# Attention and mixture-of-experts block: the row of score maxima made by VectorE and four small transfers

**Trace summary.** One profiled execution on the slowest core, in us unless ns is written; L12 is line 12 of the kernel. 1 busy time (PEld: TensorE's weight loads), 2 busy tenths in 40 slices (PEclk: granted clock), 3 DMA queues, 4 the chain that ended last, 5 costly groups with the idle time before them and its releaser, 6 DMA issues. The chain is left out here.

```text
span 1323.2 us, 23142 instructions
## 1 busy us (share of the span) xinstructions
PE 1219.2 (92%) x8526; PEld 916.0 (69%) x8526; DVE 786.7 (59%) x1648; ACT 685.4 (52%) x952; POOL 361.5 (27%) x266
## 2 busy tenths in 40 slices
PE   6799999999999999999999999999768585999994
PEld 5667777777777777777777777665447474888884
DVE  5276776767677667766766776777275122444442
ACT  4436666666666756666766666555533111222321
POOL 4411122232422322432232332121027500323322
PEclk9979999999999999999999999999979787999998
DMA  6764557687667767567876566755093249333333
GB/s 191 240 162 119 137 135 188 212 221 203 173 200 216 208 210 227 175 194 215 216 206 186 163 180 187 189 141 138 9 379 127 101 150 382 61 53 53 51 55 84
DMA packets 160733, 222.84 MB, mean 168 GB/s; under 512 B 65312, under 2 KB 132264, under 8 KB 160560
## 3 DMA queue, kind: packets, MB, share of 16 engines
q1 hardware_dynamic: 147536, 193.75, 50.8%
q0 software_dynamic: 8656, 14.63, 5.4%
q10 hardware_dynamic: 4432, 12.98, 2.6%
HBM read 129.63 MB, written 93.58 MB: 169 GB/s over the span
## 5 line engine op out<-in xcount | busy, mean ns | idle before, releaser
L537 DVE TENSOR_REDUCE mx<-side 128x1 f32<-128x400 f32 (+1 forms) x1024 | 535.3, 570 | 145.5 <-PE side L389 136.5
L432 ACT ACTIVATE prob<-st 128x1024 f32<-128x1024 f32 (+1 forms) x416 | 411.4, 1022 | 183.3 <-PE st L410 182.3
L389 PE MATMUL side<-kst,qst 96*128 96x400 f32 (+1 forms) x1024 | 329.3, 381 | 6.5 <-ACT fc L469 2.5
L410 PE MATMUL st<-qst,kst 97*128 97x512 f32 (+1 forms) x832 | 265.1, 402 | 6.0 <-ACT prob L432 3.4
L389 PEld LDWEIGHTS side<-kst,qst 96*128 96x128 f32 x1024 | 189.8, 189 | 115.7 <-issue 38.1
L422 PE MATMUL acc<-prob,v 128*32 128x256 f32 (+1 forms) x3328 | 206.0, 383 | 0.0
L410 PEld LDWEIGHTS st<-qst,kst 97*128 97x128 f32 (+1 forms) x832 | 148.0, 186 | 19.2 <-ACT prob L432 8.9
L569 POOL TENSOR_TENSOR clo<-raw,chi 128x768 fp32r<-128x768 f32 (+1 forms) x32 | 60.9, 1903 | 358.0 <-ACT chi L463 358.0
L422 PEld LDWEIGHTS acc<-prob,v 128*32 128x32 f32 (+1 forms) x3328 | 95.2, 109 | 78.5 <-issue 22.6
L575 POOL TENSOR_TENSOR flo<-fc,fhi 128x768 fp32r<-128x768 f32 (+1 forms) x32 | 61.1, 1909 | 214.9 <-ACT fhi L476 214.9
L1359 POOL DMA_INDIRECT token_sums<-yg,xg x39 | 60.9, 1561 | 197.2 <-DVE yg L1521 171.9
(11 more groups left out here) (187 smaller groups left out, 1650.7 us busy)
## 6 DMA issues: line engine op xcount, KB each, us to landing
kst<-parts_at SPq DMA_DIRECT2D x90, 400.2 KB, 5.8
parts_at<-parts SPq DMA_DIRECT2D x48, 384.0 KB, 6.6
w_at<-piece_hi SPq DMA_DIRECT2D x27, 512.0 KB, 6.6
w_at<-piece SPq DMA_DIRECT2D x27, 512.0 KB, 5.9
v<-v_at SPq DMA_DIRECT2D x32, 408.0 KB
wall<-w_at SPq DMA_DIRECT2D x8, 1536.0 KB, 20.1
wall<-w_at ACTq DMA_DIRECT2D x8, 1536.0 KB, 18.0
raw<-ctx_t SPq DMA_DIRECT2D x24, 384.0 KB, 5.3
```

What stands on the lines that cost most here:

```text
L389: pe.matmul(side[u.bank][:, 0:w], t.qst[0:96, pair, col * P:(col + 1) * P], t.kst[0:96, pair, o:o + w], start=True, stop=True).then_inc(si ...
L410: mm = pe.matmul(into[0:rows, i * 2 * NQ:(i + 1) * 2 * NQ], t.kst[0:97, GP * g + i, s * P:s * P + rows], t.qst[0:97, GP * g + i, :], start ...
L432: act.activation(prob[0:rows, s, :], st[(KT * g + s) % 2][0:rows, :], ACT.Exp, scale=float(DH) ** -0.5).then_inc(exp_done, 1)
L537: dve.tensor_reduce(mx[:, p % 2, hq, r:r + 1], side[u.bank][:, 0:RANGES[r][1]], AX.X, ALU.max)\
```

**Starting point.**

- time, median of 3 runs: 1323.2 us (1322.46 to 1326.41)
- profiled execution, its own time: 1325.27 us
- span of its trace: 1323.2 us
- busy over the span: TensorE, VectorE, ScalarE, GpSimd: 1219.2, 786.7, 685.4, 361.5 us
- from 100 to 930 us (830 us of attention): TensorE, VectorE, ScalarE: 823.5, 588.0, 537.3 us
- granted TensorE clock, 100 to 930 us: 1.00
- DMA share, 100 to 930 us: 0.66
- `mxr` reduction, turn (matmul), `mrow` copy, issue of the row's transfer: x32, each: 0.186, 0.273, 0.267, 0.651 us

**Task.**

```python
sup = relu(sup_feat @ W_fc.T + b_fc)                  # 1601 context rows, 256 wide
ref = relu(layernorm(x) @ W_fc.T + b_fc)              # 256 tokens
q = (ref @ W_q.T + b_q).reshape(bs, N1, 16, 16)
k = (sup @ W_k.T + b_k).reshape(bs, -1, 16, 16)
aff = einsum('bqhd,bkhd->bhqk', q, k) / sqrt(16)
p = softmax(aff, axis=-1)                             # needs the maximum over k for each q, h
out_h = einsum('bhqk,bkf->bhqf', p, sup)
attn = ... out_h with W_v ... + b_v
x = x + ref + attn
x = x + moe_ffn(layernorm(x))                         # 8 experts, top 2, and a shared one
```

**Modification.** VectorE transposes `mxr` (now 128 x 32, of which 8 columns are used) in blocks of 32 by 32 into `mrow`. Block i (partitions 32i to 32i+7) holds the maxima of queries 32i to 32i+31 for the eight columns, and one transfer for each block puts it into row 96, in pieces of 32 elements. The copy that negated them is gone, so the row in `kst` is filled with -1 in place of 1. The item `tm` becomes `max`, which takes no bank and only counts the scores ahead of it; the first `st` matmul waits for four transfers.

```diff
-    ["1 xp", "S", "1 xres", "V 2", "V 3", "V 4", "V 5", "tm", "S"],
+    ["1 xp", "S", "1 xres", "V 2", "V 3", "V 4", "V 5", "max", "S"],
...
-NO_BANK = ("chi", "fhi", "xchi", "V", "prev", "accout")
+NO_BANK = ("max", "chi", "fhi", "xchi", "V", "prev", "accout")
...
-PRE += [("S", 1, AHEAD - 3), ("S", 1, AHEAD - 2), ("tm", 0, 0), ("S", 1, AHEAD - 1)]
+PRE += [("S", 1, n) for n in range(AHEAD - 3, AHEAD)]
...
-        mxr = sb("mxr", [P, GQ], F32)
-        mrow = sb("mrow", [GQ, P], F32R)
+        mxr = sb("mxr", [P, 32], F32R)
+        mrow = sb("mrow", [P, 32], F32)
...
-        def pe_turn_max(pe, u, p):
-            pe.wait_ge(mx_done, p + 1)
-            bank_free(pe, u)
-            pe.transpose(side[u.bank][0:GQ, 0:P], mxr[:, :], t.ident[:, :]).then_inc(side_full, 1)
...
-                pe.wait_ge(row_in, 16 * (p + 1))
+                pe.wait_ge(row_in, 64 * (p + 1))
...
-        def act_max_row(act, u, p):
-            unit_full(act, u)
-            after(act, row_in, 16 * p)
-            act.activation(mrow[:, :], side[u.bank][0:GQ, 0:P], ACT.Copy, scale=-1.0)\
-               .then_inc(side_free[u.bank], 1)
...
-            dve.tensor_reduce(mxr[:, :], mx[:, p % 2, :, :], AX.X, ALU.max).then_inc(mx_done, 1)
+            dve.tensor_reduce(mxr[:, 0:GQ], mx[:, p % 2, :, :], AX.X, ALU.max).then_inc(mx_done, 1)
+            dve.wait_ge(mx_done, p + 1)
+            after(dve, row_in, 64 * p)
+            dve.transpose(mrow[:, :], mxr[:, :].bitcast(F32)).then_inc(mx_turned, 1)
...
-        def sp_max_row(sp, u, g):
-            unit_out(sp, u)
-            sp.dma_start(t.qst[96:97, GP * g:GP * (g + 1), :].rearrange("p a n -> p (a n)").bitcast(F32),
-                         mrow[:, :].bitcast(F32)).then_inc(row_in, 16)
+        def sp_max_row(sp, p, g):
+
+            sp.wait_ge(mx_turned, p + 1)
+            row = t.qst[96:97, GP * g:GP * (g + 1), :].rearrange("p a n -> p (a n)").bitcast(F32)
+            for i in range(P // 32):
+                sp.dma_start(row.rearrange("p (h i c) -> p h i c", i=P // 32, c=32)[:, :, i, :],
+                             mrow[32 * i:32 * i + GQ, :]).then_inc(row_in, 16)
...
-                dve.memset(t.ones, 1.0).then_inc(ones_done, 1)
+                dve.memset(t.ones, -1.0).then_inc(ones_done, 1)
+                dve.memset(mxr[:, :].bitcast(F32), 0.0).then_inc(ones_done, 1)
```

More of the change, by code:

```diff
@@ L79 @@
 ORDER = [x for step in STEP for x in step]
-AHEAD = ORDER[ORDER.index("tm"):].count("S")
+AHEAD = ORDER[ORDER.index("max"):].count("S")
 def phase_items():
@@ L111, in active @@
         return p + 5 < PHASES
-    if kind in ("S1", "tm"):
+    if kind in ("S1", "max"):
         return p + 1 < PHASES
@@ L173 @@
 UNITS = BODY_AT[2, 0, "p", 0] - BODY_AT[1, 0, "p", 0]
-assert UNITS % BANKS == 0, UNITS
 LOOP_TO = 6
@@ L257, in attention @@
         mx_done = sem("mx_done")
+        mx_turned = sem("mx_turned")
         st_full = sem("st_full")
@@ L761, in _ @@
                 sp_load_x(sp, 1, before_unit(("xres", 0, 0)))
-                sp_max_row(sp, before_unit(("tm", 0, 0)), 0)
+                sp_max_row(sp, 0, 0)
                 def body(b, at):
@@ L793, in body @@
                         if last + 1 < PHASES:
-                            sp_max_row(sp, body_unit(b, at, g, "tm", 0), behind(b, g, 1)[1])
+                            sp_max_row(sp, p + 1, behind(b, g, 1)[1])
                 batches(sp, body)
@@ L881, in _ @@
                         act_val(act, before_unit((kind, q, arg)), b, c, arg)
-                    elif kind == "tm":
-                        act_max_row(act, before_unit((kind, q, arg)), 0)
                 act.wait_ge(rest_var, 1)
@@ L911, in body @@
                                     act_val(act, body_unit(b, at, g, kind, arg), *behind(b, g, 5), arg)
-                                elif kind == "tm":
-                                    act_max_row(act, body_unit(b, at, g, kind, arg), p + 1)
                 batches(act, body)
@@ L1014, in _ @@
                         pe_score(pe, before_unit((kind, q, arg)), q, arg)
-                    elif kind == "tm":
-                        pe_turn_max(pe, before_unit((kind, q, arg)), 0)
                 pe.wait_ge(ones_in, 16)
@@ L1048, in body @@
                                     pe_score(pe, body_unit(b, at, g, kind, arg), ahead[1], arg)
-                                elif kind == "tm":
-                                    pe_turn_max(pe, body_unit(b, at, g, kind, arg), p + 1)
                                 elif kind == "out":
```

**Estimate beforehand.** TensorE was taken to bound attention. Added waits for the row of 11 us, less 4.5 us TensorE gets back, made 6 us slower, rounded down to about 4 us because some waits are made up: 1327 us, range 1317 to 1341.

**After the run.** Run time went up by 1.0%.

The changed kernel takes 1337.55 us (median of 10 runs, 1334.22 to 1344.1) against 1324.82 us (10 runs, 1319.8 to 1326.71) for the kernel before on the same chips: ratio 1.0105, 95% interval 1.0086 to 1.0125. It is 13 us slower.

What follows compares the result with a forecast made beforehand.

Steps and rivals of the forecast that it cites:

- slower by over 0.3%: Whole kernel: the likeliest of three outcomes at 0.47, against 0.33 for within 0.3% and 0.2 for faster by over 0.3%.
- TensorE bounds attention, so only its waits count: Attention, 100 to 930 us: TensorE busy 823.5 of 830 us; VectorE, ScalarE or queue work is free until TensorE waits.
- TensorE gets back 4.5 us: TensorE in attention: under 0.1 us per ordinary group, 0.3 us per late group; 0.5 to 0.6 us for each of 8 batches.
- The estimate of 0.3 us for a late group: Late group: TensorE's weight load waits 0.59 us for the maxima, about 0.4 us also counted as issue time; gain 0.3 us.
- An ordinary group waits 0 to 0.4 us, 0.2 on average: Ordinary group: row there at 170.7 to 171.3, perhaps 0.4 later, against a first matmul at 171.41.
- the 1.6 to 2.15 us assumed: Ordinary group: maxima end at 167.00, fourth transfer issued at 168.6 to 169.15, at 0.46 to 0.65 us of queue each.
- the 2.1 us that transfers of 256 KB had shown: Landing of the row's fourth transfer: 2.1 us, the shortest landing in the table of transfers.
- A late group waits 0.3 to 1.2 us, 0.8 on average: Late group, one in four: maxima end at 139.94, row there at 143.7 to 144.6, TensorE wants it at 143.4.
- per batch that is three times 0.2 and once 0.8, so 1.4 us: TensorE's added waits for the row, three ordinary groups and one late per batch: 11 us in all.

**Why the kernel became slower, and what the prediction had right.**

The forecast was 1327 us (range 1317 to 1341), slower by over 0.3% as the likeliest outcome. The kernel before takes 1324.8 us and the changed one 1337.6 us, 1.05% more. The direction held, and so did the general mechanism, a later row for which TensorE waits. The size was 13 us where about 4 were expected, and most of it arose in places that the forecast had not looked at. That the time still fell within the range is in part luck: its upper end came from waits of up to 0.4 us in every ordinary group and 1.2 us in every late one (the one in four in which VectorE is behind with the maxima). Away from GpSimd's fill and the ends of attention, the ordinary ones did not wait at all, and the late ones waited 0.36 us, one excepted.

**The main cause** is that the row of maxima reaches `qst` later, because four transfers are issued one behind the other where there was one, and TensorE, which has no slack in attention, waits for it: 15.3 us against 2.5 us. The queue needs 2.70 us for the four in place of 0.65 us. That TensorE and ScalarE drop out of the chain starts it 1.1 us sooner, less than the 2.05 us that the issue adds. Cutting the transfer of the old kernel in four and changing nothing else made it 1.8% slower, 1353.6 us, with a wait in every group. In two kernels with the same work on VectorE and the same pieces of 512 bytes, four transfers cost 8.5 us over one (1339.8 against 1331.3 us). The Trainium skill ("DMA: Bandwidth & Descriptors", section "Issuing engines are not separate DMA queues") says that the sequencer's time to start a transfer is usually small beside the transfer itself. For transfers as small as these it is not: one issue takes 0.635 us of the 1.7 us from its start to the landing, and the four together take 2.70 us.

**TensorE bounds attention, so only its waits count: right.** Groups in which the row is in time are as long as before, to within 0.1 us (one is 0.26 us longer), though VectorE has 0.21 us more and ScalarE 0.27 us less to do in each.

**TensorE gets back 4.5 us: wrong, nothing of it is left in the sum.** In ordinary groups the turn's matmul had cost nothing that shows: the interval of an ordinary group is 26.68 us after and 26.69 us before. In the late groups TensorE no longer waited 0.59 us for the maxima, but then 0.36 us for the row, and 0.28 us for a bank that the residual's sum still held; in the three late groups that no fill touches in either kernel, the interval changed by +0.05, +0.07 and +0.04 us. (The estimate of 0.3 us for a late group was also loose: 0.59 less 0.4 is 0.2.)

**An ordinary group waits 0 to 0.4 us, 0.2 on average: wrong, it waits not at all where no fill interferes.** The last issue began 2.34 us after the maxima, later than the 1.6 to 2.15 us assumed, but the undisturbed landing was 1.7 us after it, faster than the 2.1 us that transfers of 256 KB had shown. The row was complete 4.0 us after the maxima, and the first weight load wanted it at 4.4.

**A late group waits 0.3 to 1.2 us, 0.8 on average: the mechanism right, the size at the lower end.** The weight load waits 0.36 us in the three late groups without a fill, and 1.55 us in a fourth, of which more below.

**What the sum lacked is where the time went.** It took the landing of a transfer as a constant, with at most 0.4 us on top. In six groups GpSimd's fill of `slot_x`, 387 KB on another queue, is issued 1.7 us after the maxima. The old row had started ahead of it; the last of the new transfers has not, and in the group read closely the row lands 3.7 us after the start of the last issue instead of 1.7. These groups grew by 7.1 us. With the fill issued 10 to 15 us ahead of the maxima and all else as in the change, the time fell from 1337.6 to 1331.8 us, the start of the expert layer came 8.8 us earlier, and the six waits vanished. The Trainium skill (same page, same section) states that transfers started by different engines run on the same 16 DMA engines and interleave. The trace agrees: the fill goes by another queue than the row, and while the fill's 96 packets begin, from 3.04 to 4.16 us after the maxima, the packets of the row's fourth transfer, which else begin at 3.61, hold off until 4.16.

The second missing term is the ends of attention: the first group, where TensorE has nothing else to do and pays the later row in full (2.0 us), and the last (3.1 us, 0.8 of it wait and most of the rest a spell of about 6 us at a granted clock of 0.50, the lower of its two levels (1.2 GHz), which began some 2 us after TensorE's wait for the row). That last stretch took 33.3 to 36.1 us in the traces of all four kernels with four transfers, each with such a spell, and 30.6 and 31.3 us in the two with one transfer, where the clock stayed at 1.00 while TensorE worked. So the spell goes with the later row; that the wait itself brings it on is not shown. One late group of the seventh batch lost 1.3 us when the first two issues took 2.31 us.

The failing step is thus "per batch that is three times 0.2 and once 0.8, so 1.4 us": an average wait for all groups, where the loss is nought in most and 0.8 to 3.1 us in a few. The 7.1, 2.0, 1.3 and 3.1 us of those few are 13.5 us, and all the rest together -0.2 us, against the 13.2 us by which the expert layer started later.

Where the fill stands decides its cost. Issued 0.4 us after the maxima, in three other groups, its packets begin from 1.74 to 2.87 us after the maxima and have all begun before those of the fourth transfer (3.61); the row was complete at 4.2 to 4.5 us, and TensorE, which wanted it at about 4.5, did not wait. In a seventh group, where it is issued at 2.5 us, behind the last of the four, it cost nothing either; in the old kernel with its transfer cut in four the same fill came ahead of the last of them, and TensorE waited 2.3 us.

Not settled: why the row was complete only 1.2 to 2.3 us after the last of its packets had begun in the six groups, where 0.33 us is the rule; why two issues took 2.31 us in that one late group; and whether the row would have been free with the fill moved and a single transfer together, which was not tried. A kernel with one transfer and four block transposes had its own loss, 4.9 us of waits for a bank behind the transposes in the seven late groups, and stayed 0.3% above the kernel before.

**What to carry to other kernels.**

Replacing an engine's work by transfers moves it to a queue that takes them one at a time: count issue times (0.56 to 0.65 us each here) on the chain, up to the last of them, against the slack to the first reader. A transfer's landing is not a constant; look for every bulk transfer that any queue issues shortly before the last small one, and treat groups with and without one separately. On the engine that bounds, an instruction that stands between others may cost nothing that shows, as the turn of the maxima did here (0.273 us each by the profile), and then taking it away gives nothing back.

**What was not expected of the hardware.**

- A VectorE transpose of 128 x 32 took 0.211 us, and one of 32 x 32 took 0.199 us: a quarter of the partitions is hardly cheaper, so four of them took 0.84 us where one had done.
- Issuing a transfer of 8 pieces of 512 bytes took 0.651 us, one of 8 pieces of 128 bytes 0.635 us, and one of 2 pieces of 512 bytes 0.559 us. Between these three shapes the issue hardly changes.
- A transfer of 1 KB within on-chip memory landed 1.7 us after the start of its issue, and after 3.7 us in a group in which a bulk fill of another queue was issued between the second and the last of the four.
